# VectorE's order in a gated cross-attention and mixture-of-experts kernel: top eight ahead of the combined weight, gate weights one step later

### What is the reference?

```python
e = layernorm(x)                                   # (32, 112, 256)
Sim = (e @ w1)[:, :, None] + (c @ w2)[:, None, :] + einsum('bid,bjd->bij', e * w3, c) + b_sim
hq = softmax(Sim, axis=2) @ c
hc = softmax(max(Sim, axis=2), axis=1) @ e         # one row per sequence
x = x + tanh(g0) * (concat(e, hq, e * hq, e * hc) @ W_qv + b_qv)
h = layernorm(x)
gate = softmax(h @ Wg)                             # 8 experts
top_val, top_idx = top_k(gate, 2)
top_w = top_val / (sum(top_val) + 1e-9)
x = x + tanh(g1) * sum_k top_w[k] * (h @ We[top_idx[k]])
```

### What was edited?

Only the order of VectorE's instructions changes. The max and max_index of the logits come behind the copy of hc and ahead of the two wp operations. gate_weights of a group, which stood at the end of the step of the group's last tile, comes in the next step, behind nmax, a_rinv, m and h. No instruction is added or removed, and the orders of the other engines stay as they are.

```diff
--- before.py
+++ after.py
@@ -639,6 +639,8 @@
                     wait(dve, s_hT_tr, t - 1)
                     dve.tensor_scalar(h[t % 2][:, :], xt[t % TR][:, :], mv2[:, t, 0:1], rstd2[:, t:t + 1],
                                       ALU.subtract, ALU.mult).then_inc(s_h, 1)
+                if s - 1 in group_end_steps:
+                    gate_weights(group_end_steps[s - 1])
                 if s % 2 == 0 and has(s + 2):
                     stats_pair(s + 2)
                 if has(s - 1):
@@ -679,19 +681,20 @@
                 if has(s):
                     dve.wait_ge(s_hc_mm, s + 1)
                     dve.tensor_copy(hc[:, s, :], bank_r[:, HC_COL:HC_COL + KD]).then_inc(s_hc, 1)
-                    dve.wait_ge(s_hc, s + 1)
-                    if s == 0:
-                        dve.wait_ge(s_wqv, 16)
-                    wait(dve, s_qv, s)
-                    for k in range(KD):
-                        ins = dve.scalar_tensor_tensor(out=wp[:, k, :], in0=wqv[:, 3 * KD + k, :], scalar=hc[:, s, k:k + 1],
-                                                       in1=wqv[:, k, :], op0=ALU.mult, op1=ALU.add)
-                    ins.then_inc(s_wp, 1)
                 if t >= 0:
                     dve.wait_ge(s_lg, t + 1)
                     dve.max(top[:, t, :], bank_s[:, 0:E]).then_inc(s_top, 1)
                     dve.wait_ge(s_top, t + 1)
                     dve.max_index(top_idx[:, t, :], top[:, t, :], bank_s[:, 0:E]).then_inc(s_idx, 1)
+                if has(s):
+                    dve.wait_ge(s_hc, s + 1)
+                    if s == 0:
+                        dve.wait_ge(s_wqv, 16)
+                    wait(dve, s_qv, s)
+                    for k in range(KD):
+                        ins = dve.scalar_tensor_tensor(out=wp[:, k, :], in0=wqv[:, 3 * KD + k, :], scalar=hc[:, s, k:k + 1],
+                                                       in1=wqv[:, k, :], op0=ALU.mult, op1=ALU.add)
+                    ins.then_inc(s_wp, 1)
                 if s in group_end_steps:
                     if t == 0:
                         dve.wait_ge(s_iota, 1)
@@ -700,8 +703,6 @@
                 if s + 1 in front and s < B:
                     stats_tile(front[s + 1])
                 slot(s, 2)
-                if s in group_end_steps:
-                    gate_weights(group_end_steps[s])
                 slot(s, 3)
                 if s + 1 in front and s >= B:
                     stats_tile(front[s + 1])
```

More of the change, by code:

```diff
@@ L681, in _ @@
                     dve.tensor_copy(hc[:, s, :], bank_r[:, HC_COL:HC_COL + KD]).then_inc(s_hc, 1)
+                if t >= 0:
+                    dve.wait_ge(s_lg, t + 1)
+                    dve.max(top[:, t, :], bank_s[:, 0:E]).then_inc(s_top, 1)
+                    dve.wait_ge(s_top, t + 1)
+                    dve.max_index(top_idx[:, t, :], top[:, t, :], bank_s[:, 0:E]).then_inc(s_idx, 1)
+                if has(s):
                     dve.wait_ge(s_hc, s + 1)
@@ L689, in _ @@
                     ins.then_inc(s_wp, 1)
[L690 to L694, removed]
                 if s in group_end_steps:
```

### Where does the old version spend its time?

The page is one execution under the profiler, slowest core; times in us unless marked ns, Lnnn a source line. Parts: engine busy times, 40 slices in busy tenths (PEclk is TensorE's granted clock), DMA queues, the critical chain, the costliest instruction groups (busy, mean ns, idle before and its releaser), DMA issues.

```text
span 452.5 us, 7657 instructions
## 1 busy us (share of the span) xinstructions
PE 403.9 (89%) x2248; PEld 329.4 (73%) x2248; DVE 296.4 (65%) x965; ACT 214.9 (47%) x628; POOL 235.9 (52%) x311
## 2 busy tenths in 40 slices
PE   3797699989989799899989999989988989989987
PEld 1576578768778688687777878877877868778865
DVE  1556686667857675757866676686865675855474
ACT  2444545525545545354554545544554536454421
POOL 1313335545746456474753576574734566546574
PEclk9998899969999989999999999999999999999999
DMA  6953222313322322233222332332222323100001
GB/s 164 306 173 100 79 76 78 93 66 102 100 69 88 101 66 82 88 101 97 71 89 77 93 90 80 98 101 74 93 79 65 103 79 90 56 24 24 22 14 35
DMA packets 30361, 39.48 MB, mean 87 GB/s; under 512 B 4080, under 2 KB 26320, under 8 KB 30320
## 3 DMA queue, kind: packets, MB, share of 16 engines
q1 hardware_dynamic: 30320, 38.98, 28.9%
HBM read 31.63 MB, written 3.67 MB: 78 GB/s over the span
## 4 chain that ended last, share of the span: by engine, by line
PE 52%; DVE 28%; ACT 8%; issue 7%; DMA 1%; POOL 1%; SPq 1%; DVEq 0%; ACTq 0%; POOLq 0%
PE bank_m L355 22%; PE bank_q L355 7%; PE bank_q L422 6%; DVE wp L687 6%; PE bank_s L389 6%; DVE x L648 3%; PE bank_t L412 3%; DVE f L669 2%; ACT o_act L481 2%; ACT a_norm L493 2%; PE bank_r L434 2%; DVE gate_w L613 2%; ACT batt L500 2%; PE bank_r L455 2%; DVE nmax L627 1%
## 5 line engine op out<-in xcount | busy, mean ns | idle before, releaser
L481 ACT ACTIVATE o_act<-bank_m,w 128x256 f32<-128x256 f32 x162 | 67.4, 466 | 63.8 <-PE bank_m L355 63.6
L355 PE MATMUL bank_m<-wexp_hi,hT_hi 128*128 128x512 f32 x224 | 93.9, 419 | 2.1 <-DVE xt L564 2.1
L355 PE MATMUL bank_m<-wexp_hi,hT_lo 128*128 128x512 f32 x224 | 88.7, 396 | 0.0
L355 PE MATMUL bank_m<-wexp_lo,hT_hi 128*128 128x512 f32 x224 | 88.3, 394 | 0.0
L389 PE MATMUL bank_s<-cT,qT 128*112 128x375 f32 x128 | 52.3, 534 | 16.1 <-DVE top_idx L694 12.8
L739 POOL TENSOR_TENSOR o_pair<-o_act 128x512 f32<-128x512 f32 x27 | 34.7, 1285 | 40.2 <-ACT o_act L481 40.2
L430 PEld LDWEIGHTS bank_h<-aT,c_in 125*128 125x128 f32 x384 | 50.3, 200 | 2.9 <-ACT aT L496 0.8
L730 POOL TENSOR_TENSOR hq_lo<-hq,hq_hi 128x224 fp32r<-128x224 f32 x32 | 23.6, 738 | 55.3 <-ACT hq_hi L511 55.3
L430 PE MATMUL bank_h<-aT,c_in 125*128 125x112 f32 x384 | 50.2, 283 | 0.3 <-ACT aT L496 0.3
L355 PEld LDWEIGHTS bank_m<-wexp_lo,hT_hi 128*128 128x128 f32 x224 | 42.2, 189 | 10.2
L489 ACT ACTIVATE a_exp<-bank_s,nmax 112x375 f32<-112x375 f32 x32 | 18.4, 575 | 65.5 <-DVE nmax L627 65.5
(11 more groups left out here) (92 smaller groups left out, 884.9 us busy)
## 6 DMA issues: line engine op xcount, KB each, us to landing
cT<-in_ctx_t SPq DMA_DIRECT2D x32, 375.0 KB, 3.1
c_in<-in_ctx SPq DMA_DIRECT2D x32, 375.0 KB
x_in<-in_x SPq DMA_DIRECT2D x32, 112.0 KB, 2.3
out_x<-xt SPq DMA_DIRECT2D x28, 128.0 KB, 3.0
wexp<-in_L_ffn_We SPq DMA_DIRECT2D x2, 1024.0 KB, 13.8
wqv<-in_L_xattn_W_qv SPq DMA_DIRECT2D x1, 1024.0 KB, 7.7
xt<-x SPq DMA_DIRECT2D x8, 112.0 KB, 2.2
xt<-x SPq DMA_DIRECT2D x8, 96.0 KB, 2.1
```

What stands on the lines that cost most here:

```text
L355: mm = pe.matmul(dst, lhs[a], rhs[b], start=first and n == 0, stop=last and n == 2)
L481: ins = act.activation(o_act[t % 2][:, 2 * (u - 1) + j, :], bank_m[n % 2][:, j * D:(j + 1) * D], ACT.Copy, scale=w8[:, t, 2 * u + j:2 * u ...
```

### What were the times without the change?

| what | value |
|---|---|
| median time | 453.1 us |
| profiled execution, its own time | 454.66 us |
| its span | 452.5 us |
| mean granted TensorE clock | 0.981 of full speed |
| TensorE matmuls busy | 403.9 us (89%) |
| VectorE busy | 296.4 us (65%) |
| ScalarE busy | 214.9 us (47%) |
| GpSimd busy | 235.9 us (52%) |
| chain that ended last | PE 52%, DVE 28%, ACT 8%, issue 7% |

### Did it help?

Faster: a run takes 3.4% less time than it did.

The kernel after the change takes 438.24 us (median of four runs, 435.49 to 438.62) against 453.01 us before (452.90 to 454.03). The ratio is 0.9656 with a 95% interval of 0.9614 to 0.9698, so the change takes away 14.8 us. The forecast was 442 us in a range of 437 to 450. The lowest of the four runs had a mean granted clock of 0.987, the other three 0.979.

What follows compares the result with a forecast made beforehand. TensorE, busy 403.9 of 452.5 us, was taken to bound most of the span. From 453.1 us, 9 (top eight) and 4 (gate weights) came off and 2 came back: 442.1 us, range 437 to 450.

Steps and rivals of the forecast that it cites:

- What bounds the kernel: Whole span: TensorE, busy 403.9 of 452.5 us, bounds most; its idle time between two steps can be won.
- the two gains add up: Seam of two steps: TensorE's waits for max_index and a_norm shrink separately, winning 9 us and 4 us.
- The size of the gate weights: End of a group: nmax starts 1.15 us earlier behind veps, in about 14 steps; 4 us won in all.
- The size of the top eight: Ahead of the similarity product: max_index ends 1.29 us earlier; 9 of TensorE's 12.8 us wait won.
- What comes back: Behind h: where a pair's statistics also stand, moved gate weights delay x2 and the row behind; 2 us lost.
- The other side: Moved gate weights delay x2, m_nmax, batt, hc, wp 1.15 us in 16 steps; 458 us; chance of slower 0.05.

### Why was the prediction right in its time, and where its reasoning was not?

The measured 438.2 us lies inside the forecast range of 437 to 450 us, 4 us under the forecast 442. That it came so near has luck in it: the terms of the sum were not the sizes that the runs showed.

**What bounds the kernel: right.** The prediction said that TensorE's idle time at the seam of two steps is what can be won. The span fell by 16.3 us in the profiles and TensorE's busy time by 3.0 us; 13.3 us are idle time.

**That the two gains add up: wrong, and this is the step that failed.** The prediction added 9 us for the top eight and 4 us for the gate weights, each from a wait of its own. Alone, the top eight ahead of wp gave 456.0 us against 453.0 before (ratio 1.0044), the gate weights in the next step gave 445.6, and both gave 438.2:

| | gate weights at the end of the step | gate weights behind nmax, a_rinv, m and h |
|---|---|---|
| top eight behind wp | 453.0 us; TensorE waits 12.8 us for max_index, 17.4 us for a_norm | 445.6 us; 12.8 and 7.6 |
| top eight ahead of wp | 456.0 us; 2.3 and 27.1 | 438.2 us; 2.3 and 9.3 |

The waits say one half of why. Two paths meet at the transposition of the attention: TensorE's own order, which begins with the similarity product and so with max_index, and VectorE's order, which leads through nmax to a_norm. At the end of a group VectorE's path was the longer one. There the early top eight only moved TensorE's idle time from one wait to the next (12.8 to 2.3 and 17.4 to 27.1 us over the whole kernel); of the 12.8 us, 9.6 stood at seven such places, and only the 3.2 us at four others were won outright. With the gate weights moved alone, nmax starts within 0.1 us of the product's end behind eleven of thirteen groups, so that the product is what it waits for, and the early product is then worth 7.3 us (445.6 to 438.2).

The other half is the clock, for which the prediction had no term. The top eight alone was 4.6 us ahead of the kernel before in the fifteenth batch. Then the granted clock fell four times, each time right behind a wait for a_norm of 1.77 to 3.25 us, and the four steps took 7.4 us more. That the long waits brought the clock down is read from this order in time; no run tested it by itself. So that the top eight alone was no faster does not mean that it saved nothing. In the profiles TensorE's idle time fell by 2.1 us with the top eight alone, by 8.2 with the gate weights alone and by 13.3 with both, which is only 3.0 more than the first two together. The spans differ from a sum by 8.5 us, and the other 5.5 are TensorE's busy time, for the same instructions at a lower clock (means of 0.970 and 0.973 with one move, 0.979 with both).

**The main cause of the 14.8 us is that TensorE's idle time at the seams fell (13.3 us in the profiles), since two reasons for it were taken away together: VectorE's gate weights ahead of nmax, 7.5 us of time by themselves, and the late release of bank_s, 7.3 us once they were gone.** Some 2 of the 7.3 us lie in TensorE's busy time, which fell from 403.0 to 400.9 us at a mean clock of 0.979 after 0.973. That the second reason is the bank's release and not the order as such is shown by a kernel that kept wp ahead of the top eight but had the logits in another PSUM bank: with the gate weights moved it took 437.4 us, with an interval that overlaps that of the full change, and with them in the old place 454.3 us. That the first can be undone by VectorE's time ahead of nmax is shown by padding in its place: 1.3 us per group between veps (the last small operation of the statistics) and nmax gave 440.8 us, 4.6 us gave 507.1, the latter at a mean clock of 0.932.

**The size of the gate weights: too small.** The prediction took 1.15 us per group from one step. In the twelve steps that can be read the time from veps to nmax runs from 1.15 to 3.38 us with a mean of 2.36: it had taken the shortest. It also let nmax start at once behind veps, where the similarity product still ran; counted from the product's end, 0.81 us could be won in that step and 1.56 us in the mean of thirteen. That is the term that was mis-sized, 4 us against 7.5 measured.

**The size of the top eight: 9 us forecast, 10.5 us of the wait gone, 7.3 us of time** with the gate weights moved. With the gate weights in their old place the kernel was 3 us slower, after a lead of 4.6 us that the clock took back.

**What comes back: 2 us forecast, not shown.** The prediction expected the moved gate weights to fit in most steps into VectorE's idle time ahead of x, 2.12 us, and to hold up x only in some. It read the 2.12 us in a step that does not follow a group's end, and so gets no gate weights. In the thirteen that do, the kernel before idled 0.68 to 2.93 us there, 1.37 in the mean, and after the change x started 4.31 us behind nmax in the mean instead of 3.81. TensorE did get a new wait of 6.2 us for batt_rinv; but with the gate weights moved further, behind batt_rinv, the time was 436.4 us, its interval overlaps that of the full change, and most of the wait had moved elsewhere.

**The other side: not seen.** The rival, that the delay of x and of wp in each of 16 steps ends at 458 us, did not happen to the full change. The top eight alone did end slower, for a reason that the prediction had not: idle time gathered in one longer piece, and TensorE's granted clock falling behind it. In one such place TensorE was busy 1.75 of 5 us and the clock was 0.63 over the next 4 us; in the kernel before it was busy 3.56 of 5 us there and the clock stayed at 1.00.

The Trainium skill, "TensorE: Matmul & The Clock Gate", in "What's actually happening", says that the clock has two states, 1.2 and 2.4 GHz, and is set by how busy the engine was recently. This case's trace agrees: the 0.63 is the mean of four stretches of 1 us, one at 1.00 and three at 0.50.

### What carries over to other kernels?

Before adding the gains of two moves, find where their paths meet: if both feed the same instruction, shortening the one that is shorter at present only moves the wait, until the longer one is cut. Where they do not meet, the gain stands. And idle time that gathers in one piece may cost a second time through the clock, so look at the granted clock and at the place in the trace where a lead is lost before calling a move worthless. Read the length of what is moved in all steps and not in one, since another engine may stretch it. A wait for a shared PSUM bank can be tested by giving one user another bank, with all orders as they were.

### What did the runs show of the hardware?

Small operations of VectorE were stretched while GpSimd ran an addition. In the kernel before, gate_w (128x4) takes 0.22 us in the quickest of its twelve executions and 1.33 us in the slowest. At the end of one group gate_w ran from 186.09 to 187.08 us and the last operation of the gate weights, w, from 187.34 to 187.94; GpSimd's timeline there:

```profile
185.77 1.29 POOL L739 TENSOR_TENSOR o_pair<-o_act 128x512 f32<-128x512 f32 x1
187.14 0.77 POOL L741 TENSOR_TENSOR o_pair<-o_pair 128x256 f32<-128x256 f32 x1
```

The first ends at 187.06 and the second at 187.91 us, each within 0.03 us of the end of VectorE's operation. Plain copies of 128x256 were stretched too: 0.27 us at the quickest and 1.39 us at the slowest in the kernel with thirteen of them per group. The Trainium skill, "SBUF — State Buffer", in "SBUF: two separate sides", says that VectorE and GpSimd share one pair of ports as an exclusive lock, which a VectorE operation needs when it runs in a two-port mode or, against a GpSimd operation that reads SBUF, when it has two inputs in SBUF, and that whichever starts first keeps it for its whole instruction. This trace agrees: GpSimd's addition had started 0.32 us ahead of gate_w, and gate_w ended 0.02 us behind it.

The granted clock decided small differences. The top eight moved alone was 453.4 to 453.8 us at a mean clock of 0.977, and 457.2 to 457.8 us at 0.966, the same kernel each time. Longer waits in one piece were followed by a lower clock where shorter ones were not: in the kernel before, waits of 0.74 and 1.44 us in one step were followed by a clock of 1.00, and with the top eight alone one wait of 3.25 us in the same step by 0.63 over 4 us.
